# dt pieces of a state-space scan placed behind the convolution taps, with three of dt's steps on ScalarE instead of VectorE

**Profile.** The page is one execution under the profiler, slowest core; times in us unless marked ns, Lnnn a source line. Parts: engine busy times, 40 slices in busy tenths (PEclk is TensorE's granted clock), DMA queues, the critical chain, the costliest instruction groups (busy, mean ns, idle before and its releaser), DMA issues.

```text
span 1727.9 us, 39037 instructions
## 1 busy us (share of the span) xinstructions
PE 1561.0 (90%) x14272; PEld 766.5 (44%) x14272; DVE 1311.0 (76%) x2004; ACT 906.3 (52%) x1585; POOL 1119.6 (65%) x1099
## 2 busy tenths in 40 slices
PE   2789899989889899899999897878999999999997
PEld 1244444445445444444444444443444444444443
DVE  6769869868868868877977976657777777777774
ACT  2564354364364444545446435327766666666662
POOL 0348738738827837847856865967767767777773
PEclk9999999999999999999999998989999999999999
DMA  7031151151151142124124019320111110111101
GB/s 235 9 98 31 29 140 31 29 119 50 24 115 52 25 100 69 27 64 109 25 56 118 21 46 244 57 50 21 49 50 37 56 57 31 55 40 46 37 26 62
DMA packets 214764, 109.80 MB, mean 64 GB/s; under 512 B 133876, under 2 KB 185776, under 8 KB 214576
## 3 DMA queue, kind: packets, MB, share of 16 engines
q1 hardware_dynamic: 214576, 107.37, 23.3%
HBM read 80.57 MB, written 26.76 MB: 62 GB/s over the span
## 4 chain that ended last, share of the span: by engine, by line
PE 50%; POOL 18%; issue 14%; DVE 11%; ACT 5%; DMA 1%; SPq 0%; POOLq 0%; ACTq 0%; DVEq 0%
PE ps_in L781 10%; PE ps_in L941 8%; PE ps_yo L956 7%; PE ps_yd L956 7%; POOL xend L1688 6%; PE ps_in L803 4%; PE ps_s L941 4%; PE ps_t L941 4%; DVE pre L1293 3%; POOL y L1708 3%; POOL zg L1717 3%; POOL y L1702 2%; POOL rinv L1735 1%; POOL sq L1725 1%; DVE mix L1381 1%
## 5 line engine op out<-in xcount | busy, mean ns | idle before, releaser
L1089 ACT ACTIVATE decay<-ps_d 128x512 f32<-128x512 f32 x256 | 149.5, 592 | 246.5 <-PE ps_d L843 151.1
L1688 POOL TENSOR_TENSOR xend<-xpad,decay 128x256 f32<-128x256 f32 x256 | 215.4, 861 | 66.6 <-PE ps_yo L880 43.4
L781 PE MATMUL ps_in<-u_hi,w_hi 128*128 128x512 f16 x576 | 220.6, 383 | 30.0 <-DVE pre L1293 16.5
L803 PE MATMUL ps_in<-w_out,zg 128*128 128x512 f32 x512 | 233.0, 609 | 16.3 <-DVE pre L1293 15.3
L781 PE MATMUL ps_in<-u_hi,w_lo 128*128 128x512 f16 x576 | 219.8, 382 | 0.0
L781 PE MATMUL ps_in<-u_lo,w_hi 128*128 128x512 f16 x576 | 219.7, 381 | 0.0
L1381 DVE TENSOR_TENSOR mix<-decay,gb 128x1024 f32<-128x1024 f32 x128 | 197.0, 1539 | 16.2 <-ACT decay L1089 15.9
L1794 POOL TENSOR_TENSOR gate_sum<-gate_sum,gate_part 128x512 f32<-128x512 f32 x88 | 142.1, 1615 | 102.7 <-DVE gate_part L1609 102.4
L1293 DVE SCALAR_TENSOR_TENSOR pre<-ps_in,cws,pre 128x511 f32<-128x511 f32 (+2 forms) x240 | 179.1, 746 | 27.1 <-ACT pre L1029 21.4
L803 PEld LDWEIGHTS ps_in<-w_out,zg 128*128 128x128 f32 x512 | 96.9, 194 | 150.3 <-issue 150.3
L941 PE MATMUL ps_in<-xt_hi,gu_w 128*128 128x512 f16 x352 | 133.9, 380 | 5.7 <-DVE gate_sum L1609 2.5
(11 more groups left out here) (192 smaller groups left out, 3735.7 us busy)
## 6 DMA issues: line engine op xcount, KB each, us to landing
ebc<-e_dram SPq DMA_DIRECT2D x256, 64.0 KB, 2.7
u<-u_t SPq DMA_DIRECT2D x9, 1024.0 KB, 5.2
res<-u_tok SPq DMA_DIRECT2D x32, 256.0 KB, 3.4
x_dram<-res SPq DMA_DIRECT2D x32, 256.0 KB, 2.2
xa<-x_dram SPq DMA_DIRECT2D x8, 1024.0 KB, 5.9
xr<-x_dram SPq DMA_DIRECT2D x32, 256.0 KB, 2.7
out<-xr SPq DMA_DIRECT2D x32, 256.0 KB, 2.0
fw_words<-gu_words SPq DMA_DIRECT2D x32, 176.0 KB, 4.4
```

Of the source, the lines that this page charges most:

```text
L781: last = mm(ps_in[bk][:, :], w[:, k, col:col + P], u[:, k, :], start=(k == 0 and j == 0), stop=(k == KT - 1 and j == 2))
L803: last = mm(ps_in[bk][:, :], zg[:, k, tt * P:(tt + 1) * P], w_out[:, k, :], start=(k == 0), stop=(k == CT - 1))
L1089: ac(decay[:, n % NG, :, :].rearrange("p a b -> p (a b)"), ps_d[n % 2][:, :], ACT.Exp).then_inc(e_done, 1)
L1688: g_.tensor_tensor(xend[:, pairs, :], xpad[:, c % 2, pairs, :], decay[:, g, :, CH - 1:CH].broadcast_to([P, CT, 2 * HD]), ALU.mult).then_in ...
```

**Old kernel.**

| | before |
|---|---|
| median of 3 runs | 1726.03 us (1725.42 to 1727.12) |
| the profiled execution | 1729.69 us, span 1727.9 us |
| PE busy | 1561.0 us (90%) |
| VectorE (DVE) busy | 1311.0 us (76%), 2004 instructions |
| ScalarE (ACT) busy | 906.3 us (52%), 1585 instructions |
| GpSimd (POOL) busy | 1119.6 us (65%) |
| chain that ended last | PE 50%, POOL 18%, issue 14%, DVE 11%, ACT 5% |
| granted PE clock | 0.978 |

**Computes.**

```python
zxbcdt = u @ in_proj_w.T                      # u: 512 x 512 a sequence
z, xBC, dt_raw = jnp.split(zxbcdt, [D_INNER, D_INNER + CONV_DIM], axis=-1)
xBC = silu(causal_conv4(xBC, conv_w) + conv_b)
dt = jax.nn.softplus(dt_raw + dt_bias)        # 512 x 64 heads
A = -jnp.exp(A_log)
dA = dt * A
dA_cum = jnp.cumsum(dA, axis=2)               # within chunks of 64 tokens
L = _causal_decay(dA)                         # exp of differences of dA_cum
Y_diag = einsum(C, B, L, x * dt)              # within a chunk
# states carried over chunks with exp(dA_cum), then y = Y_diag + Y_off + x * D
yg = y * silu(z)
yn = yg * rsqrt(mean(yg * yg) + EPS) * norm_weight
return yn @ out_proj_w.T
```

**Change tried.** The first dt step on VectorE (minus the absolute value) goes; ScalarE makes |v| itself as it takes the dt tile from PSUM, and the exponential gets the scale -1. The square of the quotient and the product with A also become ScalarE instructions, each between two pieces of VectorE's chain: the square in slot 11, the product in slot 19. VectorE's five pieces now stand in slots 7, 10, 13, 18 and 20 and the last in slot 22, the second piece has only the multiply, and the polynomial starts in the third. The chain has 22 counted steps for 25. ScalarE's exponentials of the scan and its logarithm move from slot 20 to 21, and the store of the parts from 22 to 23.

```diff
--- before.py
+++ after.py
@@ -59,9 +59,10 @@
 
 W_BLOCKS = [(0, NH + 2 * NS)] + [(NH + 2 * NS + i * 4 * P, 4 * P) for i in range(2 * DI // (4 * P))]
 W_NEEDED = {"dt": 1, "x0": 2, "x4": 3, "z0": 4, "z4": 5}
-DT_STEPS = 25
-DT_PART = [1, 3, 7, 12, 16]
-DT_SLOT = {7: 0, 9: 1, 13: 2, 17: 3, 19: 4}
+DT_STEPS = 22
+DT_ACT = 5
+DT_PART = [0, 2, 3, 10, 13]
+DT_SLOT = {7: 0, 10: 1, 13: 2, 18: 3, 20: 4}
 SPLIT_SLOT = {1: (0, 1), 2: (2, 3)}
 NORM_AT = 3
 DEC = 352
@@ -676,7 +677,7 @@
                         load_ebc(b, (0, 2, 9, 17).index(n))
                     if n == 0:
                         load_dec(b)
-                    if n == 22 and st.proj is not None:
+                    if n == 23 and st.proj is not None:
                         store_parts(b + 1)
                     if n == 28 and st.proj is not None:
                         load_head(b + 1)
@@ -1002,22 +1003,31 @@
                 bk, _, full = st.bank("dt")
                 act.wait_ge(in_full[bk], full)
                 need(act, dt_dve, st.proj * DT_STEPS)
+                ac(dtb[:, :], ps_in[bk][:, 0:LH], ACT.Abs, bias=dtbias[:, 0:1], scale=uundo[:, 0:1]).then_inc(dt_act, 1)
                 ac(dta[:, :], ps_in[bk][:, 0:LH], ACT.Identity, bias=dtbias[:, 0:1], scale=uundo[:, 0:1])\
                     .then_inc(in_free[bk], 1)
 
             def exp_dt(b):
-                act.wait_ge(dt_dve, b * DT_STEPS + 1)
-                ac(dtb[:, :], dtb[:, :], ACT.Exp).then_inc(dt_act, 1)
+                act.wait_ge(dt_act, b * DT_ACT + 1)
+                ac(dtb[:, :], dtb[:, :], ACT.Exp, scale=-1.0).then_inc(dt_act, 1)
+
+            def square_dt(b):
+                act.wait_ge(dt_dve, b * DT_STEPS + 3)
+                ac(dtc[:, :], dtb[:, :], ACT.Square).then_inc(dt_act, 1)
+
+            def times_a(b):
+                act.wait_ge(dt_dve, b * DT_STEPS + 13)
+                ac(dtb[:, :], dtd[:, :], ACT.Identity, scale=aneg[:, 0:1]).then_inc(dt_act, 1)
 
             def exp_cs(b):
 
-                act.wait_ge(dt_dve, b * DT_STEPS + 17)
+                act.wait_ge(dt_dve, b * DT_STEPS + 14)
                 need(act, e_out, b * E_OUT)
                 ac(ecs[:, :], dte[:, :], ACT.Exp).then_inc(ecs_done, 1)
                 ac(ends[:, :], dte[:, CH - 1:LH:CH], ACT.Exp).then_inc(ends_done, 1)
 
             def ln_dt(b):
-                act.wait_ge(dt_dve, b * DT_STEPS + 15)
+                act.wait_ge(dt_dve, b * DT_STEPS + 13)
                 ac(dtc[:, :], dta[:, :], ACT.Ln).then_inc(dt_act, 1)
 
             def take_conv(st, name):
@@ -1103,7 +1113,11 @@
                     use_in(st, n)
                     if st.proj is not None and n == 6:
                         exp_dt(st.proj)
-                    if st.proj is not None and n == 20:
+                    if st.proj is not None and n == 11:
+                        square_dt(st.proj)
+                    if st.proj is not None and n == 19:
+                        times_a(st.proj)
+                    if st.proj is not None and n == 21:
                         exp_cs(st.proj)
                         ln_dt(st.proj)
                 tail(st)
@@ -1174,6 +1188,10 @@
                 i = int(name[1])
                 if i < 4:
                     weights_scaled(*((2, range(2, KT)), (3, range(2)), (3, range(2, KT)), (4, range(KT)))[i])
+                if i == 2:
+                    square_dt(0)
+                if i == 3:
+                    times_a(0)
                 if i == 4:
                     ln_dt(0)
                     exp_cs(0)
@@ -1294,27 +1312,21 @@
                                                  pre[:, m, d:L], ALU.mult, ALU.add)
                     ins.then_inc(conv_chain if j < 2 else in_free[bk], 1)
 
-            def dt_first(st):
-                bk, free, _ = st.bank("dt")
-                dve.wait_ge(in_free[bk], free + 1)
-                need(dve, dt_act, st.proj * 2)
-                v.scalar_tensor_tensor(dtb[:, :], dta[:, :], -1.0, dta[:, :], ALU.mult, ALU.min).then_inc(dt_dve, 1)
-
             def dt_second(b, part):
 
 
                 ch = Chain(dve, dt_dve, DT_STEPS, b)
                 ch.k = DT_PART[part]
                 if part == 0:
-                    dve.wait_ge(dt_act, b * 2 + 1)
+                    dve.wait_ge(dt_act, b * DT_ACT + 2)
                     ch.step(v.tensor_scalar(dtc[:, :], dtb[:, :], 2.0, None, ALU.add))
                     ch.step(v.reciprocal(dtd[:, :], dtc[:, :]))
                 elif part == 1:
                     ch.step(v.tensor_tensor(dtb[:, :], dtb[:, :], dtd[:, :], ALU.mult))
-                    ch.step(v.tensor_tensor(dtc[:, :], dtb[:, :], dtb[:, :], ALU.mult))
+                elif part == 2:
+                    dve.wait_ge(dt_act, b * DT_ACT + 3)
                     ch.step(v.tensor_scalar(dtd[:, :], dtc[:, :], LOG1P[7], LOG1P[6], ALU.mult, ALU.add))
                     ch.step(v.tensor_tensor(dtd[:, :], dtd[:, :], dtc[:, :], ALU.mult))
-                elif part == 2:
                     for k in range(5, 0, -1):
                         ch.step(v.scalar_tensor_tensor(dtd[:, :], dtd[:, :], LOG1P[k], dtc[:, :], ALU.add, ALU.mult))
                 elif part == 3:
@@ -1322,9 +1334,9 @@
                     ch.step(v.scalar_tensor_tensor(dtd[:, :], dta[:, :], 0.0, dtd[:, :], ALU.max, ALU.add))
 
                     ch.step(v.tensor_scalar(dta[:, :], dtd[:, :], 1e-18, None, ALU.max))
-                    ch.step(v.tensor_scalar(dtb[:, :], dtd[:, :], aneg[:, 0:1], None, ALU.mult))
                 else:
 
+                    dve.wait_ge(dt_act, b * DT_ACT + 4)
                     need(dve, ends_done, b)
                     ch.step(v.tensor_tensor_scan(dte[:, :], mask[:, :], dtb[:, :], 0.0, ALU.mult, ALU.add))
                     need(dve, parts_out, b * PARTS_OUT)
@@ -1337,8 +1349,8 @@
             def dt_third(b):
 
                 ch = Chain(dve, dt_dve, DT_STEPS, b)
-                ch.k = 20
-                dve.wait_ge(dt_act, b * 2 + 2)
+                ch.k = 17
+                dve.wait_ge(dt_act, b * DT_ACT + 5)
                 ch.step(v.tensor_tensor(dtc[:, :], dtc[:, :], dte[:, :], ALU.subtract))
                 ch.step(v.tensor_copy(ld_parts[:, 0, :], dtc[:, :]))
                 ch.step(v.tensor_tensor(dtf[:, :], dtc[:, :], ld_parts[:, 0, :], ALU.subtract))
@@ -1493,11 +1505,9 @@
                         if f"o{tt}" in st.at(n - NORM_AT):
                             take_out(st, tt)
                     if st.proj is not None:
-                        if n == 5:
-                            dt_first(st)
                         if n in DT_SLOT:
                             dt_second(st.proj, DT_SLOT[n])
-                        if n == 21:
+                        if n == 22:
                             dt_third(st.proj)
                     for k, part in DECODE_AT[st.kind].get(n, []):
                         decode(b, k, part)
@@ -1571,7 +1581,6 @@
             split_lo(0, range(KT))
             weights_lo(1)
             pro = Stage("pro", 0)
-            dt_first(pro)
             taps(pro, "B")
             dt_second(0, 0)
             taps(pro, "C")
```

**Forecast.** PE, VectorE and GpSimd were taken to drive each other, with waits going from VectorE to GpSimd. 2 less 0.7, plus 0.5, less 0.5 gives 1.3 us a stage, 9 us over seven: 1717 us, between 1706 and 1727.

**After the run.** Change in run time: -0.28%.

| | before | after |
|---|---|---|
| median | 1727.44 us (1725.19 to 1732.01) | 1722.38 us (1717.99 to 1728.88) |
| ratio of the two | | 0.9972, 95% interval 0.9964 to 0.9981 |
| span of the profiled execution | 1727.9 us | 1716.2 us |
| granted PE clock, profiled execution | 0.978 | 0.972 |
| time from the first decay factor of stage 1 to that of stage 7, six stages | 810.1 us | 803.3 us |

The kernel became 0.28% faster, 5.1 us by the medians; 9 us were forecast, counted from the 1726.03 us of the first three runs. The profiled execution after is the fastest of all its executions, so its own 11.7 us overstate the gain.

What follows compares the result with a forecast made beforehand.

Steps and rivals of the forecast that it cites:

- In slot 9 about 2 us leave the path: VectorE's slot 9: yoff and x0's taps go first, only the 0.8 us multiply follows, so about 2 us a stage are saved.
- The polynomial steps come back in slot 13, 0.7 us: VectorE's slot 13: the two polynomial steps moved out of slot 9 cost some 0.7 us a stage there.
- The absolute value is off the path: Early in a scan stage, where PE is full: removing VectorE's 0.94 us absolute value was not counted as path.
- Slot 17's shorter piece is worth only 0.5 us, as GpSimd carries the path: Slot 17's piece loses the 1.98 us product and moves behind x2's taps; credited only 0.5 us a stage.
- The scan comes behind x3's taps, about 2 us later, and that costs perhaps 0.5 us a stage: Scan and logarithm with its two table loads come about 2 us later; ScalarE had waited 3.53 us; cost perhaps 0.5 us.
- ScalarE held at the hand-overs makes it slower: In-order ScalarE, held at two hand-overs and the later scan, delays decay factors 1 us a stage: 1733 us; slower had chance 0.11.
- No new table load: ScalarE's three added 256-column instructions, about 0.4 us each, 1.2 us a stage, were expected to need no new table load.
- order: Theory for the placement alone: taps and yoff no longer standing behind a dt piece is what paid; about 1723 us.
- load: Rival for the placement alone: VectorE's shorter program, 4.1 us a stage nominally, is what paid; 1727 to 1728 us.

**Why the gain came, and why it was half of what was forecast.**

The forecast was 9 us faster, 1717 us, from 1726.03 us; measured were 5.1 us by the medians (1727.44 to 1722.38, ratio 0.9972, 0.9964 to 0.9981). VectorE runs dt's steps as a chain of pieces. The change hands three of its instructions to ScalarE (the absolute value, the square and the product with A: the hand-overs), and moves the pieces behind the taps (the placement); the piece with the scan and two casts, the scan piece, goes from slot 19 to 20, behind the taps of x3.

**The main cause.** The gain is small because the scan piece was put in slot 20. With the hand-overs to ScalarE alone, all pieces at their old places, the kernel was 0.95% faster (ratio 0.9905, 16 us); with the scan piece alone at its new place besides, 0.42% (0.9958). With the whole change but the scan piece back in slot 19 it was 0.78% faster (0.9922), and the whole change on that chip 0.21% (0.9979). So the place of one piece of five VectorE instructions costs 9 to 10 us, more than the change brings; the exponentials, the logarithm, the last piece and the store moved one slot with it in both comparisons, and their share was not separated. There is a gain at all because VectorE stands in PE's way less: PE's idle time in seven scan stages fell from 75.9 to 60.4 us in the two traces, and to 56.5 us with the hand-overs alone.

**How it costs that.** The piece takes longer in slot 20. From the start of its scan to its end it took 3.4 us in the kernel before, 4.3 us with the hand-overs alone, and 3.5 us with the whole change but the piece in slot 19; in slot 20 it took 5.5 us with the whole change, 5.4 us with the hand-overs and only the scan piece moved, and 5.0 us with the placement alone. In the last three GpSimd's multiply of the state, an instruction of 2.0 to 2.4 us, runs beside it. In the changed kernel it is the first cast that is long, 1.93 us in every stage for 0.29 us before, and it ended 0.14 us behind GpSimd's instruction; with the placement alone it is the scan, 2.41 us for 0.94 us, and the cast has 0.54 us. A stage of the changed kernel keeps VectorE busy for 108.2 us, as long as before (108.4), though three instructions with 4.1 us in the profile are gone; with the piece in slot 19 it is 105.0 us. The Trainium skill, "SBUF — State Buffer", section "Who interferes with whom", says that a cast in a two-port mode and a GpSimd instruction exclude each other for the whole of an instruction, by the order in which they are issued; the trace agrees in that the cast, begun 0.6 us behind GpSimd's instruction, did not end before it. Behind the piece stands the mix for which PE waits, 15.2 us over the scan. That the meeting with GpSimd makes up the cost, and not the place in VectorE's order alone, is read from the traces; no run kept the piece in slot 20 and took the meeting away.

**The clock.** PE's pause of up to 2.2 us there was followed, in all six middle stages of the changed kernel, by 3.4 us or more at 1.2 GHz (granted clock 0.50) that the kernel before, with pauses of 1.1 us at that place, never had. Over the seven stages PE was at the half clock for 51 us instead of 31, and was busy with its 1461 or so matmuls for 123.6 to 127.2 us a stage instead of 122.4 to 125.0. The Trainium skill, "TensorE: Matmul & The Clock Gate", section "What's actually happening", says that the gate sets the clock by how busy PE has lately been; the trace agrees in that each fall in the scan followed a pause, of 1.5 us or more. The granted clock of whole executions was 0.978 to 0.979 in the middle before and 0.969 to 0.970 after. Among executions of one and the same kernel those with a clock lower by 0.001 took about 0.8 us longer, taken over all the kernels run here (0.4 to 1.4 us in nine groups of executions, the other way round in a group of six); by that, 7 us of what the change freed went to the clock (an estimate from these runs: 9 times 0.8). The clock alone does not make up the cost of the scan piece's place: with the hand-overs and only that piece in slot 20 the clock was 0.975 and the ratio 0.9958, with the whole change but the piece in slot 19 they were 0.973 and 0.9922. That a pause causes the fall was not tried by itself.

**Point by point.**

- "In slot 9 about 2 us leave the path": right in place. Measured from the first decay factor of a stage, yoff of slot 10 came 2.9 us earlier (2.0 us with the hand-overs alone), the y of slot 12 2.0 us.
- "The polynomial steps come back in slot 13, 0.7 us": right; the lead fell from the 2.0 us at the y of slot 12 to 1.2 us at the next yoff.
- "The absolute value is off the path": fits the trace, as the yoff of slot 6, right behind it, came 29.4 us into a stage before and after; it was not tried alone.
- "Slot 17's shorter piece is worth only 0.5 us, as GpSimd carries the path": too low. The yoff of slot 18 came 5.5 us earlier (2.9 us with the hand-overs alone), and the hand-overs alone brought 16 us, 2.3 us a stage, where the whole sum allowed 1.3. Of the 5.5 us only 0.3 us were left at the yoff of slot 26, behind the scan piece (stages 1 and 2).
- "The scan comes behind x3's taps, about 2 us later, and that costs perhaps 0.5 us a stage": this is the step that failed. In stages 1 and 2 the piece did begin 2.1 us later than before, but ended 4.1 us later, as it took 5.5 us for 3.4. Its new place cost 9 to 10 us, 1.3 to 1.4 us a stage, and not on ScalarE, where I had put it: what the traces show is the longer piece on VectorE, PE's wait for the mix behind it, and more time at the half clock.
- "PE's clock" was no term of the sum. Of stages with 3.4 us at the half clock the shortest took 134.2 us before and 132.9 us after, which is the 1.3 us of the sum, though its terms were wrong by more. But stages with 10 us or more of it, none before, were two of six after (135.8 and 134.1 us). The six together took 810.1 us before and 803.3 us after, 1.1 us a stage.
- "ScalarE held at the hand-overs makes it slower", the rival: the kernel did not become slower. The holds were 1.5 us and 0.7 us a stage, the first of them ahead of a wait of 5.7 us for PE. With the product issued a slot later the kernel took 1721.34 us, ratio 0.9953; by the ratios that is 3.3 to 4.5 us better, and as the intervals overlap it may be nothing.
- "No new table load": right, 42 table loads in the seven stages before and after.

**What was open between order and load.** The placement without the hand-overs made the kernel 0.28% faster (1725.42 us, ratio 0.9972), the hand-overs without the placement 0.95%, both together 0.21 to 0.28%. The two do not add up: both take away waits of PE for the taps (23 us over the scan before, none with the placement, 10.3 us with the hand-overs alone), and the placement brings its own waits, for the mix and for a res, in either case. Moving the scan piece yet one slot on, behind the mix, did away with the wait for the mix and brought waits for yoff (11.3 us) and for the decay factors (9.0 us), at 1721.21 us, ratio 0.9950.

**What to carry to other kernels.**

When work is taken off an engine, make that change alone first, and only then move what is left: here the moves made along with it cost about 12 of 16 us, 9 to 10 of them by one piece. The time that a profile gives an instruction may be mostly a wait for another engine, and depends on what that engine runs at that moment, so a moved piece must be priced at its new place, with the other engine's timeline beside it: the same five instructions took 3.4 to 5.5 us here. And look at what pauses of the matmul engine the new order makes in one place: half-clock stretches followed one pause of 2.2 us in nearly every stage here, and pauses of 1.1 us at that place in none.

**What the runs showed of the hardware.**

- One and the same cast of 128x256 elements took 0.29, 0.36, 0.54, 0.64 or 1.93 us (means of seven in the kernel before, with the scan piece back in slot 19, with the placement alone, with the hand-overs alone, and in the changed kernel), and the scan ahead of it 0.94, 1.21, 2.41, 1.75 and 1.23 us. Both were longest where GpSimd's multiply of the state ran beside them.
- The granted clock fell to half for 3.4 us and more after many of PE's pauses of 1.5 to 2.7 us in stretches in which it was otherwise busy, and not after pauses of 1.1 us at the same place. No pause in the scan was longer than 2.7 us.
- Half-clock time did not always lengthen a stage: one with 3.4 us of it and two with 6.8 us all took 132.9 us in the changed kernel, one with 13.7 us took 135.8. Other waits may have hidden it; that was not tried.
